# Softplus in two visits per group, a router by replaced matches, B and C rows in column quarters, and a new order of work

## What was changed

Softplus is evaluated on ScalarE for half of the inner channels (1024 columns) per visit, twice per group in place of four times, and its logarithm is written over `soft`. The router takes the maximum with a reduction, and finds the weights that are kept by replacing the two best with 0 (`match_replace`) and subtracting what is left from the weights. The projection that gives the rows of B and C runs as four matmuls of 64 columns into four groups of 32 output partitions, in place of one of 256 columns into 32 partitions; the copy out of PSUM and the write to DRAM follow this layout (one copy of 128x64, four writes). The order of work in `iteration` is new on TensorE, VectorE, ScalarE and GpSimd.

```diff
-            def soft_exp(g, q):
-                pq = g * NQ + q
-                reached(act, sp_c, pq)
-                reached(act, sp_ln, pq)
-                act.wait_ge(z_done, g * NI + 2 * q + 2)
-                nc.scalar.activation(soft[:], delta[:, 2 * q:2 * q + 2, :].rearrange("p a t -> p (a t)"), ACT.Abs).then_inc(sp_abs, 1)
-                act.wait_ge(sp_abs, pq + 1)
+            def soft_exp(g, h):
+
+                pp = g * 2 + h
+                reached(act, dt_done, pp * 2)
+                act.wait_ge(z_done, g * NI + 4 * h + 4)
+                nc.scalar.activation(soft[:], delta[:, 4 * h:4 * h + 4, :].rearrange("p a t -> p (a t)"), ACT.Abs).then_inc(sp_abs, 1)
+                act.wait_ge(sp_abs, pp + 1)
                 nc.scalar.activation(soft[:], soft[:], ACT.Exp, scale=-1.0).then_inc(sp_exp, 1)
...
-            def soft_ln(g, q):
-                pq = g * NQ + q
-                act.wait_ge(sp_exp, pq + 1)
-                reached(act, dt_done, pq)
-                nc.scalar.activation(lnv[:], soft[:], ACT.Ln, bias=1.0).then_inc(sp_ln, 1)
+            def soft_ln(g, h):
+                pp = g * 2 + h
+                act.wait_ge(sp_c, pp * 2 + 2)
+                nc.scalar.activation(soft[:], soft[:], ACT.Ln, bias=1.0).then_inc(sp_ln, 1)
...
-                    last = nc.tensor.matmul(ps[0:2 * N, PS_B, 0:NT], w_xbc[:, ic, :], u[:, ic, :],
-                                            start=(ic == 0), stop=(ic == NI - 1))
+                    for c in range(4):
+                        last = nc.tensor.matmul(ps[2 * N * c:2 * N * (c + 1), PS_B, 0:NT // 4], w_xbc[:, ic, :],
+                                                u[:, ic, c * (NT // 4):(c + 1) * (NT // 4)],
+                                                start=(ic == 0), stop=(ic == NI - 1), skip_group_check=True)
...
-                nc.scalar.copy(bc_sb[:], ps[0:2 * N, PS_B, 0:NT]).then_inc(bc_made, 1)
+                nc.scalar.copy(bc_sb[:], ps[:, PS_B, 0:NT // 4]).then_inc(bc_made, 1)
...
-                nc.vector.tensor_copy(held[:, 1:2], neg_half[:, 0:1]).then_inc(small_done, 1)
-                after(n + 4)
+                    nc.vector.max(top[:, b, :], wt[:, b, 0:NE]).then_inc(small_done, 1)
+                after(5 + GB)
+                nc.vector.tensor_copy(two[:, :, 0:2], top[:, :, 0:2]).then_inc(small_done, 1)
+                after(6 + GB)
                 hold()
                 for b in range(GB):
-                    nc.vector.max_index(idx[:, b, :], top[:, b, :], wt[:, b, :])
-                nc.vector.tensor_copy(held[:, 1:2], neg_half[:, 0:1]).then_inc(small_done, 1)
-                after(n + 5)
-                nc.vector.tensor_copy(idf, idx[:, :, 0:2]).then_inc(small_done, 1)
-                after(n + 6)
-                for s in range(2):
-                    last = nc.vector.tensor_tensor(
-                        eq[:, :, s, :], iota[:].rearrange("p (o e) -> p o e", o=1).to_broadcast([P, GB, NE]),
-                        idf[:, :, s:s + 1].to_broadcast([P, GB, NE]), ALU.is_equal)
-                last.then_inc(small_done, 1)
-                after(n + 7)
-                nc.vector.tensor_tensor(eq[:, :, 0, :], eq[:, :, 0, :], eq[:, :, 1, :], ALU.add).then_inc(gate_step, 1)
-                dve.wait_ge(gate_step, j * 2 + 1)
-                nc.vector.tensor_tensor(wt, wt, eq[:, :, 0, :], ALU.mult).then_inc(gate_step, 1)
-                dve.wait_ge(gate_step, j * 2 + 2)
-                nc.vector.tensor_copy(g_rep, wt_rep.to_broadcast([P, GB, NE, 16])).then_inc(grep_done, 1)
+                    nc.vector.match_replace(out=left[:, b, :], in_to_replace=two[:, b, :], in_values=wt[:, b, :],
+                                            imm_value=0.0).then_inc(small_done, 1)
+                after(6 + 2 * GB)
+                last = None
+                for b in range(GB):
+                    last = nc.vector.tensor_tensor(g_rep[:, b], wide(wt[:, b, 0:NE]), wide(left[:, b, 0:NE]), ALU.subtract)
+                last.then_inc(gate_set, 1)
```

On ScalarE the start of the new order reads:

```diff
                 if cur:
+                    step_size(g, 3)
                     decays(g, 0)
-                    step_size(g, 3)
+                    decays(g, 1)
+                    soft_exp(g, 1)
+                    decays(g, 2)
+                    decays(g, 3)
```

More of the change, by code:

```diff
@@ L116, in decoder_layer @@
         ln_rs = {k: sb("ln_rs_" + k, [P, GB]) for k in "ate"}
-        small = sb("small", [P, 8 * 16 * GB])
+        small = sb("small", [P, 128])
         def part(mem, at, *dims):
@@ L283, in _ @@
             nc.gpsimd.memset(zeros[:], 0.0).then_inc(const_done, 1)
+            nc.gpsimd.memset(small[:, 84:128], -1.0).then_inc(const_done, 1)
             nc.gpsimd.memset(v_aug[:, :, :, DH + 1:32], 0.0).then_inc(att_zero, 1)
@@ L653, in iteration @@
                 if cur:
-                    decays(g, 1)
+                    decays(g, 4)
+                    gate_raw(g, 3)
+                    decays(g, 5)
                 if p2:
@@ L657, in iteration @@
                 if cur:
[L658 to L664, removed]
+                    decays(g, 6)
                 if nxt:
@@ L668, in iteration @@
                     y_back(g - 1, 7)
+                if cur:
+                    decays(g, 7)
+                if p2:
+                    experts_norm(g - 2, 1)
                 if nxt:
@@ L671, in iteration @@
                 if cur:
-                    decays(g, 5)
-                    decays(g, 6)
+                    decays(g, 8)
+                    decays(g, 9)
+                    soft_one(g, 1)
+                if p1:
+                    squares("t", g - 1, 0)
                 if p2:
                     experts_x(g - 2, 0)
-                if cur:
-                    decays(g, 7)
                 if p1:
-                    squares("t", g - 1, 0)
                     variance("t", g - 1, 0)
@@ L681, in iteration @@
                 if cur:
-                    soft_exp(g, 2)
-                    decays(g, 8)
-                    decays(g, 9)
+                    decays(g, 10)
                 if p2:
                     experts_x(g - 2, 1)
+                if cur:
+                    decays(g, 11)
+                    decays(g, 12)
+                if p1:
+                    squares("t", g - 1, 1)
+                    attention_x(g - 1, 0)
+                if cur:
+                    decays(g, 13)
                 if nxt:
@@ L688, in iteration @@
                     squares("a", g + 1, 1)
[L689 to L696, removed]
+                    variance("a", g + 1, 0)
                 if p1:
                     attention(g, p2, 0, "qk", 0)
+                if cur:
+                    decays(g, 14)
                 if p2:
@@ L700, in iteration @@
                     router_exp(g - 2)
[L701 to L705, removed]
                 if p1:
                     attention(g, p2, 0, "qk", 1)
+                if cur:
+                    decays(g, 15)
+                if p1:
                     attention(g, p2, 0, "qk", 2)
+                if p2:
+                    experts_silu(g - 2)
+                if p1:
+                    attention(g, p2, 0, "qk", 3)
@@ L723, in iteration @@
                 if cur:
-                    decays(g, 15)
-                    decays(g, 16)
+                    decays(g, 17)
+                    skip_term(g, 2)
+                    skip_term(g, 3)
+                    decays(g, 18)
                 if nxt:
@@ L728, in iteration @@
                 if cur:
[L729 to L732, removed]
+                    soft_ln(g, 1)
+                    decays(g, 19)
                 if nxt:
@@ L735, in iteration @@
                 if cur:
-                    decays(g, 18)
+                    decays(g, 20)
+                    decays(g, 21)
                 if nxt:
@@ L758, in iteration @@
                     decays(g, 25)
+                    decays(g, 26)
                 if p1:
@@ L761, in iteration @@
                 if cur:
-                    decays(g, 26)
+                    decays(g, 27)
                 if p1:
@@ L766, in iteration @@
                 if cur:
-                    decays(g, 27)
+                    y_back(g, 1)
+                    decays(g, 28)
+                    decays(g, 29)
                 if p1:
@@ L785, in iteration @@
                 if p1:
+                    attention(g, p2, 0, "o", 1)
+                if cur:
+                    decays(g, 31)
+                    skip_term(g, 4)
+                if p1:
+                    attention(g, p2, 0, "wide")
                     attention(g, p2, 1, "qk", 0)
+                    attention(g, p2, 1, "qk", 1)
                 if cur:
                     decays(g, 32)
-                if p1:
-                    attention(g, p2, 1, "qk", 1)
-                if cur:
-                    skip_term(g, 4)
+                    decays(g, 33)
                 if p1:
@@ L820, in iteration @@
                     u_silu(j, 0)
```

(139 more changed lines are left out.)

399 lines of the change are left out of this document (160 added, 239 removed).

## What the kernel has to compute

```python
# mixer, I = 1024 inner channels, N = 16 states, R = 128
h_in, gate = split(x @ in_proj.T)
u = silu(conv4(h_in) + conv_b)
ts, Bm, Cm = split(u @ x_proj.T, [R, R + N])
dt = softplus(ts @ dt_proj.T + dt_b)
dA = exp(dt[..., None] * -exp(A_log));  dBx = (dt * u)[..., None] * Bm[:, :, None, :]
h[t] = dA[t] * h[t - 1] + dBx[t]
y = (einsum(h, Cm) + D * u) * silu(gate);  out = y @ out_proj.T
# experts
weights = softmax(x @ router_w.T);  top 2 kept:  gate = weights * topk_mask
out = sum over e of gate[e] * (silu(x @ down_w[e].T) @ up_w[e].T)
```

## Where the time went without the edit

| what | value |
| --- | --- |
| time, median of 3 (lowest, highest) | 5236.79 us (5234.45, 5239.43) |
| span of the profiled execution | 5221.2 us |
| TensorE (PE) busy | 4699.5 us, 90% |
| VectorE (DVE) busy | 4617.0 us, 88% |
| ScalarE (ACT) busy | 4384.6 us, 84% |
| GpSimd (POOL) busy | 4311.4 us, 83% |
| mean share of the 16 DMA engines | about 20% |

### Its profile

One profiled execution on the slowest core, in us unless ns is written; L12 is line 12 of the kernel. 1 busy time (PEld: TensorE's weight loads), 2 busy tenths in 40 slices (PEclk: granted clock), 3 DMA queues, 4 the chain that ended last, 5 costly groups with the idle time before them and its releaser, 6 DMA issues. The chain is left out here.

```text
span 5221.2 us, 141020 instructions
## 1 busy us (share of the span) xinstructions
PE 4699.5 (90%) x51012; PEld 3370.9 (65%) x51012; DVE 4617.0 (88%) x6307; ACT 4384.6 (84%) x9314; POOL 4311.4 (83%) x3466
## 2 busy tenths in 40 slices
PE   4789999999999999999999999999999999998976
PEld 3566666666666666666666666666666666666653
DVE  2889999999999999999999999999999999998961
ACT  3788889888898888889988898988889888888862
POOL 2888888888898888888888888888889888888860
PEclk8899999999999999999999999999999999999986
DMA  3202222212222211222221222221222221122200
GB/s 118 74 29 79 70 76 78 78 41 74 72 71 78 78 58 56 72 74 78 74 78 36 78 69 78 78 78 41 73 72 70 78 78 57 57 72 71 66 13 7
DMA packets 114706, 350.31 MB, mean 67 GB/s; under 512 B 13056, under 2 KB 14848, under 8 KB 113920
## 3 DMA queue, kind: packets, MB, share of 16 engines
q1 hardware_dynamic: 114048, 341.51, 20.2%
HBM read 323.64 MB, written 17.83 MB: 65 GB/s over the span
## 5 line engine op out<-in xcount | busy, mean ns | idle before, releaser
L304 POOL TENSOR_TENSOR ring<-du,bc 128x512 f32<-128x512 f32 x2048 | 2594.2, 1284 | 622.0 <-PE ps L1128 408.5
L472 ACT ACTIVATE ps<-delta,a_neg 128x254 f32<-128x254 f32 x4096 | 1767.9, 467 | 38.3 <-DVE ring L1508 25.5
L313 POOL TENSOR_TENSOR ring<-ring,bc 128x512 f32<-128x512 f32 x1280 | 1703.3, 1337 | 109.1 <-DVE ring L1508 106.7
L1508 DVE TENSOR_TENSOR_SCAN ring<-ps,ring 128x512 f32<-128x512 f32 x1280 | 1549.1, 1215 | 102.6 <-ACT ps L472 83.6
L1128 PE MATMUL ps<-ident,ring 128*128 128x128 f32 x8192 | 1096.3, 278 | 46.8 <-POOL ring L313 41.6
L1128 PEld LDWEIGHTS ps<-ident,ring 128*128 128x128 f32 x8192 | 926.1, 142 | 253.2 <-issue 169.7
L1508 DVE TENSOR_TENSOR_SCAN ps<-ps,ring 128x512 f32<-128x512 f32 x768 | 933.6, 1216 | 116.5 <-ACT ps L472 109.7
L1492 DVE TENSOR_TENSOR ring<-ps,bc 128x512 f32<-128x512 f32 x768 | 527.7, 687 | 15.7
L627 ACT ACTIVATE probs_mem<-ps 128x768 f32<-128x768 f32 (+1 forms) x512 | 445.6, 911 | 105.7 <-PE ps L1072 99.5
L1196 PE MATMUL ps<-w_in,xt_a 128*128 128x256 f32 x2048 | 474.3, 386 | 16.1 <-DVE hc L1623 8.1
L1176 PE MATMUL ps<-xt_a,w_in 128*128 128x256 f32 x2048 | 472.0, 384 | 7.6 <-DVE hc L1623 4.1
(11 more groups left out here) (144 smaller groups left out, 6915.0 us busy)
## 6 DMA issues: line engine op xcount, KB each, us to landing
w_in<-in_w_in SPq DMA_DIRECT2D x256, 512.0 KB, 3.7
bc<-bc_rows SPq DMA_DIRECT2D x256, 512.0 KB, 5.1
x_new<-in_x SPq DMA_DIRECT2D x32, 512.0 KB, 7.4
x_res<-in_x SPq DMA_DIRECT2D x32, 512.0 KB, 6.7
enc<-in_ctx SPq DMA_DIRECT2D x64, 256.0 KB, 3.1
out<-x_att SPq DMA_DIRECT2D x32, 512.0 KB, 2.8
w_outp<-in_w_outp SPq DMA_DIRECT2D x1, 2048.0 KB, 8.1
bc_rows<-bc_sb SPq DMA_DIRECT2D x32, 32.0 KB, 1.5
```

Source lines behind the costliest of these rows:

```text
L304: nc.gpsimd.tensor_tensor(ring[:, s % RING, :].rearrange("p (n t) -> p n t", n=2), du[:, q % 2, (ic % 2) * NT:(ic % 2 + 1) * NT].rearrange ...
L313: nc.gpsimd.tensor_tensor(ring[:, s % RING, :], ring[:, s % RING, :], bc[:, s % RS, 2:4, :].rearrange("p a t -> p (a t)"), ALU.mult).then_ ...
L472: nc.scalar.activation(ps[:, s % DAR, (n % 2) * NT:(n % 2 + 1) * NT].rearrange("p (b t) -> p b t", b=GB)[:, :, 1:T], delta[:, ic, :].rearr ...
L1508: nc.vector.tensor_tensor_scan(state, ps[:, s % DAR, :], ring[:, s % RING, :], 0.0, ALU.mult, ALU.add).then_inc(h_done, 1)
```

## Forecast, written ahead of the run

No engine alone was taken to bound the kernel: TensorE and VectorE near full, the rest mutual waiting. Some 50 us each on those two, 30 to 40 on ScalarE, less about 20, was given as 65 us less: 5170 us, range 5105 to 5240.

## Timing with the edit

Faster: a run takes 1.8% less time than it did.

The changed kernel takes 5139.82 us (median of 4 runs, 5136.49 to 5144.95) where the kernel before takes 5238.11 us: a ratio of 0.9815, 95% interval 0.98 to 0.9829, 98 us or 1.9% faster.

A forecast was written before the change was run, and what follows sets the result against it.

The forecast's parts named there:

- 50 us on TensorE: Matmuls of the B and C rows, 116.5 us: should shrink if the four column groups overlap; estimated 50 us, 0 to 85 possible.
- the 65 us: Whole kernel: the total saving forecast from all engines' terms, giving 5170 us, 1.3% faster.
- way to a slower kernel: Early softplus of the second half waits for TensorE, stalling the scan 3 to 4 us a group: near 5280 us; slower 0.16.
- The step that a saving on TensorE or VectorE, both near full, shortens the iteration nearly in full: Steady stretch of 160 us: TensorE busy 149.0 us, VectorE 148.6, so savings on either shorten the iteration nearly in full.
- VectorE's 55 us: Router on VectorE: drops comparisons and small operations, gains a replacement and a wider subtraction; 55 us saved net.
- The comparison pair that was priced at 38.4 us: Router on VectorE: the pair of comparisons that the change drops, counted as 38.4 us of its saving.
- ScalarE's 176 us, of which 30 to 40 us count: Softplus on ScalarE: table loads save 123 us, wider functions 53 us; 30 to 40 us count as shorter scan waits.
- Minus 20 us for the new order fitting worse: Order of work in the iteration: about 20 us taken back for places where the new order fits worse.

## Looking back

### Why the prediction was right in its total, and where its steps missed

Forecast were 5170 us, range 5105 to 5240, faster with 0.76; measured 5139.82 us. The direction held and the range held it, but the total came together from terms that were wrong in both directions, so a part of the hit is luck. The sum has a flaw of its own: 50 us on VectorE, 50 us on TensorE and 30 to 40 us on ScalarE, less 20 us for the order, are 110 to 120 us; the 65 us come out only if VectorE's and TensorE's 50 us are one and the same gain, which the prediction doesn't say. The measured gain is 98 us. The 5280 us given for the way to a slower kernel are likewise the forecast plus 3.4 us a group, not 3 to 4 us beyond what is saved.

**Main cause of the measured outcome.** The new order of work and the operations it is laid out for pay together; neither paid without the other. All three new operations in the old order, their pieces placed by hand, took 5421.83 us, 181 us more than the kernel before. The new order with the old operations (narrow softplus, old router, wide matmuls of the B and C rows, which then hold a part of their sum) took 5326.67 us, or 5314.59 us with ScalarE's copy of these rows at its old place; with 60 us of stalls at the head of TensorE's loop taken off by subtraction that is near the kernel before (5254 against 5241 us). Both together take 5140 us, 98 us less. In the trace the gain shows as waits that are gone: VectorE's idle time fell by 97.1 us, from 604.2 to 507.1 us, 43.5 us of it waits of the scan for ScalarE's decays and 35.0 us waits of the softplus steps for ScalarE, while its own work rose by 14.4 us. Within the new order two parts could be priced: softplus (38 us come back when ScalarE's two wide visits are undone) and one place, ScalarE's copy of the B and C rows, which stands two decay pairs earlier than in the old layout (53 us come back when it is moved later). That early place pays only with the short matmuls: with the wide ones ScalarE stood 82.9 us at the copy, and moving it changed the time by 5 us.

**The step that a saving on TensorE or VectorE, both near full, shortens the iteration nearly in full: false for TensorE.** The B and C rows in column quarters alone, in the old order, saved 81 us of TensorE's matmuls, and the time rose by 8 us. Some 47 us of the saving did not even leave TensorE, whose busy time fell by 34.5 us while other lines took longer; and TensorE stood 71.8 us, for 7.8 us before, at a transpose that waits for ScalarE's copy of the rows. A busy share of 93% in a stretch did not make it the engine that sets the pace. The 50 us on TensorE's account did not come from a shorter TensorE; as far as the runs show, what the short matmuls gave, they gave by letting the copy stand earlier.

**VectorE's 55 us: mis-sized, and VectorE as a whole did not get shorter.** The router's lines went from 145.1 to 133.5 us busy, and VectorE's total rose by 14.4 us. Added alone in the old order, beside the other two operations, the new router took 29.5 us off its lines (146.5 to 117.0 us) and nothing off the time (5421.83 against 5423.69 us). So the operation saves about half of the 55 us, and more than half of that is lost between the kernel before and the changed one, in the new order. The comparison pair that was priced at 38.4 us was mostly something else than work: one comparison took 160 ns at best and up to 1206 ns. The same lengthening is seen at other instructions after the change: a copy of 4 elements at 809 ns, a product of 16 elements at 719 ns, and the softplus subtraction, 1149 ns for 756.

**ScalarE's 176 us, of which 30 to 40 us count: borne out in the new order.** ScalarE's busy time fell by 167.7 us. With the narrow softplus and its table loads put back on ScalarE alone, the kernel took 5177.65 us, 38 us more. The mechanism was the forecast one: the scan waited 72 us more for decays. In the old order the same softplus cost 175 us in place of giving any (5423.69 against 5248.66 us).

**Minus 20 us for the new order fitting worse: wrong, and the largest miss in kind.** The order was treated as a risk beside the operations. With the old softplus the new order with the new router and rows was still 63 us faster than before, while the old order, as the pieces were placed there, lost with the new operations. The forecast way to a slower kernel, ScalarE's second half of step sizes at the head of the iteration, did not come: the step sizes waited 6.8 us for TensorE in all after, 13.3 us before.

What stays open: how much of the 181 us that the new operations lose in the old order comes from the hand placing, how much from TensorE's lower clock there (0.956 for 0.976 in the mean), and the order's worth free of the loop stalls, which no run shows directly. How the gain divides between order and operations can't be said in one sum, since each needs the other.

### What to carry to other kernels

In a kernel of in-order engines that wait for each other, price a cheaper operation at its two neighbours: who has to take its result, and at which fixed place of that engine's program. If the taker does not move earlier, the saving becomes a wait; if it moves and the operation is then slow, the taker stalls with everything behind it. And compare the busy time and the idle time of each engine near full apart: here VectorE's work grew by 14.4 us, and 97.1 us less waiting paid for it and for the gain.

### What the runs showed of the hardware that was not expected

**A tiny VectorE instruction can last until GpSimd's instruction ends.** The timelines of both engines at the router, before and then after:

```profile
1829.48 2.50 POOL L304 TENSOR_TENSOR ring<-du,bc 128x512 f32<-128x512 f32 x2 [1.08 <-PE ps L1128]
...
1830.89 1.21 DVE L1604 TENSOR_TENSOR small<-iota,small 128x16 f32<-128x16 f32 x2
1831.94 0.72 POOL L292 TENSOR_TENSOR ln_rs_a<-ln_rs_a,neg_half 128x2 f32<-128x2 f32 x1
```

```profile
1801.26 1.26 POOL L315 TENSOR_TENSOR ring<-ring,bc 128x512 f32<-128x512 f32 x1
...
1801.36 0.15 DVE L1450 COPY held<-neg_half 128x1 f32<-128x1 f32 x1
...
1801.43 0.23 DVE L1579 MAX8 small<-small 128x8 f32<-128x8 f32 x2
...
1801.69 0.85 DVE L1581 COPY small<-small 128x4 f32<-128x4 f32 x1
1802.48 1.25 POOL L306 TENSOR_TENSOR ring<-du,bc 128x512 f32<-128x512 f32 x1
```

The copy of 4 elements starts while GpSimd multiplies, and ends at 1802.54, with GpSimd's instruction (1802.52); the shortest of its kind took 169 ns. The comparison starts in GpSimd's second product and the pair ends at 1832.10, just behind it (1831.98). A copy of one element (0.15 us) and two MAX8 (0.23 us) in the time of the same GpSimd instruction were not held up. The profile counts the long ones as busy time, with no wait beside them. The Trainium skill, page SBUF — State Buffer, section SBUF: two separate sides, says that VectorE and GpSimd share a pair of ports that one of them holds for a whole instruction while the other is blocked, for VectorE's two-port forms or, against a GpSimd operation that reads SBUF, those with two SBUF inputs. The traces agree: the comparison has two inputs in SBUF, and GpSimd's product reads SBUF. No run here separated it from another cause.

**TensorE's loop stalls at its head in some kernels and not in others.** With the wide matmuls in the new order TensorE stood 4.3 to 4.7 us on average at the head of each of 14 loop rounds, in all four such kernels: with the wide matmuls alone put back 66.2 us (copy of the rows at its early place) and 59.6 us (later place), and with all old operations, again early and later:

```profile
PE ps L1227 <- issue: 59.7, 14, 5.6
```

```profile
PE ps L1228 <- issue: 60.1, 14, 4.9
```

The changed kernel has one such wait there (4.0 us) and the kernel before none, though their loops branch as often. The Trainium skill, page Runtime: NRT & Kernel Launch, section Instruction fetch mechanics, says that a taken branch whose target is not in the current window of fetched code makes a DMA fetch that execution waits for. That would look like these stalls; that it is one, and why only these kernels pay it, no run here shows.
